# A fused cross-attention and mixture-of-experts kernel: PSUM banks, issue order and small loads rearranged

**Profiler page.** One profiled execution on the slowest core, in us unless ns is written; L12 is line 12 of the kernel. 1 busy time (PEld: TensorE's weight loads), 2 busy tenths in 40 slices (PEclk: granted clock), 3 DMA queues, 4 the chain that ended last, 5 costly groups with the idle time before them and its releaser, 6 DMA issues.

```text
span 404.6 us, 7373 instructions
## 1 busy us (share of the span) xinstructions
PE 364.5 (90%) x2056; PEld 300.9 (74%) x2056; DVE 299.8 (74%) x1087; ACT 208.2 (51%) x597; POOL 221.5 (55%) x284
## 2 busy tenths in 40 slices
PE   2576879798998999999999999898999999999995
PEld 1264668586887888787888888686878878888874
DVE  1377899577785898888867867787775678777666
ACT  3375556364555656555565456454555556534240
POOL 1255444744556465747545564746536664647573
PEclk9999999899999999999999999999999999999999
DMA  6864533242322333332333233332322332200000
GB/s 150 259 193 141 166 96 101 74 121 74 100 96 89 116 98 112 113 112 75 99 108 86 87 100 112 112 113 61 104 86 84 103 101 65 62 27 24 26 26 26
DMA packets 30455, 39.44 MB, mean 97 GB/s; under 512 B 4176, under 2 KB 26416, under 8 KB 30416
## 3 DMA queue, kind: packets, MB, share of 16 engines
q1 hardware_dynamic: 28688, 38.74, 31.8%
q10 hardware_dynamic: 1728, 0.24, 0.4%
HBM read 31.63 MB, written 3.67 MB: 87 GB/s over the span
## 4 chain that ended last, share of the span: by engine, by line
PE 44%; DVE 20%; issue 15%; POOL 12%; ACT 5%; DMA 3%; SPq 0%; DVEq 0%; POOLq 0%; ACTq 0%
PE bank_m L352 21%; PE bank_q L352 6%; PE bank_s L385 6%; DVE wp L694 4%; PE bank_h L429 4%; PE bank_q L420 4%; DVE s_junk L634 3%; DMA x_in<-in_x 3%; POOL o_pair L750 2%; ACT o_act L472 2%; DVE xt L573 2%; POOL rstd L773 2%; PE bank_t L393 1%; DVE f L704 1%; POOL rstd L794 1%
## 5 line engine op out<-in xcount | busy, mean ns | idle before, releaser
L352 PE MATMUL bank_m<-wexp_hi,hT_hi 128*128 128x512 f32 x224 | 94.7, 423 | 13.9 <-DVE xt L573 8.4
L472 ACT ACTIVATE o_act<-bank_m,w 128x256 f32<-128x256 f32 x162 | 67.0, 470 | 56.9 <-PE bank_m L352 56.8
L352 PE MATMUL bank_m<-wexp_lo,hT_hi 128*128 128x512 f32 x224 | 89.0, 397 | 0.0
L352 PE MATMUL bank_m<-wexp_hi,hT_lo 128*128 128x512 f32 x224 | 88.8, 396 | 0.0
L352 PEld LDWEIGHTS bank_m<-wexp_hi,hT_hi 128*128 128x128 f32 x224 | 42.4, 189 | 24.6 <-DVE xt L573 9.9
L385 PE MATMUL bank_s<-cT,qT 128*112 128x375 f32 x128 | 49.3, 509 | 10.2 <-ACT qT L535 10.2
L750 POOL TENSOR_TENSOR o_pair<-o_act 128x512 f32<-128x512 f32 x27 | 35.5, 1315 | 32.2 <-ACT o_act L472 32.2
L429 PEld LDWEIGHTS bank_h<-aT,c_in 125*128 125x128 f32 x384 | 48.0, 192 | 2.7 <-ACT aT L491 0.7
L352 PEld LDWEIGHTS bank_m<-wexp_lo,hT_hi 128*128 128x128 f32 x224 | 42.4, 189 | 10.1
L429 PE MATMUL bank_h<-aT,c_in 125*128 125x112 f32 x384 | 47.9, 274 | 0.3 <-ACT aT L491 0.3
L352 PEld LDWEIGHTS bank_m<-wexp_hi,hT_lo 128*128 128x128 f32 x224 | 42.6, 190 | 6.0
(11 more groups left out here) (88 smaller groups left out, 843.3 us busy)
## 6 DMA issues: line engine op xcount, KB each, us to landing
cT<-in_ctx_t SPq DMA_DIRECT2D x32, 375.0 KB, 3.8
c_in<-in_ctx SPq DMA_DIRECT2D x32, 375.0 KB
x_in<-in_x SPq DMA_DIRECT2D x32, 112.0 KB, 2.3
out_x<-xt SPq DMA_DIRECT2D x28, 128.0 KB, 3.3
wexp<-in_L_ffn_We SPq DMA_DIRECT2D x8, 256.0 KB, 3.7
wqv<-in_L_xattn_W_qv SPq DMA_DIRECT2D x1, 1024.0 KB, 12.2
xt<-x SPq DMA_DIRECT2D x8, 112.0 KB, 2.2
xt<-x SPq DMA_DIRECT2D x8, 96.0 KB, 2.1
```

Of the source, the lines that this page charges most:

```text
L352: mm = pe.matmul(dst, lhs[a], rhs[b], start=first and n == 0, stop=last and n == 2)
L472: ins = act.activation(o_act[t % 2][:, 2 * (u - 1) + j, :], bank_m[n % 2][:, j * D:(j + 1) * D], ACT.Copy, scale=w8[:, t, 2 * u + j:2 * u ...
```

**Timings so far.**

| | before |
|---|---|
| time, median of 3 (lowest to highest) | 407.58 us (407.02 to 408.63) |
| the profiled execution: its time, its span | 406.41 us, 404.6 us |
| TensorE busy | 364.5 us (90%) |
| VectorE busy | 299.8 us (74%) |
| ScalarE busy | 208.2 us (51%) |
| GpSimd busy | 221.5 us (55%) |
| mean granted TensorE clock | 0.996 |
| share of the chain that ended last | TensorE 44%, VectorE 20%, issue 15%, GpSimd 12% |

**Reference program.**

```python
def layer(x, ctx):                       # x (32,112,256), ctx (32,375,256)
    e = layernorm(x)
    Sim = (e @ w1)[:, :, None] + (ctx @ w2)[:, None, :] + einsum('bid,bjd->bij', e * w3, ctx) + b_sim
    A = softmax(Sim, axis=2)
    hq = einsum('bij,bjd->bid', A, ctx)
    batt = softmax(max(Sim, axis=2), axis=1)
    hc = einsum('bi,bid->bd', batt, e)[:, None, :]
    x = x + tanh(g_xattn) * (concat([e, hq, e * hq, e * hc]) @ W_qv + b_qv)
    h = layernorm(x)
    gate = softmax(h @ Wg)               # 8 experts
    top_w = the two largest gates, over their sum
    return x + tanh(g_ffn) * (sum over the two chosen experts of top_w * (h @ We[expert]))
```

**Change tried.**

- Eight idle products of the identity matrix stand at TensorE's start, two more in step -1 and five in step 0; they write the third unit bank, which nothing reads then.
- The expert units rotate through three PSUM banks instead of two. The transposed e and the transposed row maxima share one bank (`bank_er`), and the gate logits go to free columns of `bank_t`.
- TensorE issues the f products after the unit of place 0, the attention product after the transposes, and the unit of place 1 after the logits (up to step B).
- On VectorE the sums with w1, the reciprocal, h, the combined weight, f and the gate's maxima have new places; in step 0 the reciprocal and the shift come ahead of the sum. On ScalarE the copies of the attention product and of f come later, and in step 0 the normalised weights (a_norm) come after qT. On GpSimd the low parts come before the unit of place 2.
- Seven loads of small weights become two, from arrays packed outside the kernel, and ScalarE runs one exponential on a constant at the start.

```diff
 
         ident = sb("ident", [P, P])
-        wsim_cols = sb("wsim_cols", [P, 3 * KD])
-        w1_rows = sb("w1_rows", [L, D])
-        bsim = sb("bsim", [L, 1])
-        gates = sb("gates", [P, 2])
+        cols = sb("cols", [P, 3 * KD + KD * E])
+        rows = sb("rows", [P, 3 + 2 * D])
+        wsim_cols = cols[:, 0:3 * KD]
+        wg = cols[:, 3 * KD:3 * KD + KD * E].rearrange("q (k e) -> q k e", k=KD)
+        gates = rows[:, 0:2]
+        bsim = rows[0:L, 2:3]
+        w1_rows = rows[0:L, 3:3 + D]
+        bqv_rows = rows[0:L, 3 + D:3 + 2 * D]
+        act_zero = sb("act_zero", [1, 1])
+        act_one = sb("act_one", [1, 1])
         tg = sb("tg", [P, 2])
-        bqv_rows = sb("bqv_rows", [L, D])
         tgb = sb("tgb", [L, D])
         wqv = sb("wqv", [P, NF, D])
         wqv_hi = sb("wqv_hi", [P, 2 * KD, D], F32R)
         wqv_lo = sb("wqv_lo", [P, 2 * KD, D], F32R)
-        wg = sb("wg", [P, KD, E])
         wexp = sb("wexp", [P, KD, E, D])
         wexp_hi = sb("wexp_hi", [P, KD, E * D], F32R)
         wexp_lo = sb("wexp_lo", [P, KD, E * D], F32R)
@@ -182,14 +186,15 @@
         bank_s = bank("bank_s")
         bank_t = bank("bank_t")
         bank_q = bank("bank_q")
-        bank_e = bank("bank_e")
+        bank_er = bank("bank_er")
         bank_h = bank("bank_h")
-        bank_r = bank("bank_r")
-        bank_m = [bank("bank_m0"), bank("bank_m1")]
-        LG_COL = 128
-
-        s_small = sem("s_small")
-        s_wsim = sem("s_wsim")
+        bank_m = [bank(f"bank_m{p}") for p in range(3)]
+        MT_COL = KD * L
+        LG_COL = CT * L
+
+        s_cols = sem("s_cols")
+        s_rows = sem("s_rows")
+        s_zero = sem("s_zero")
         s_wqv = sem("s_wqv")
         s_wexp = [sem(f"s_wexp{u}") for u in range(UNITS)]
...
@@ -360,20 +365,27 @@
                         pe.wait_ge(s_hT_lo, t + 1)
                     if t == 0:
                         pe.wait_ge(s_wexp_lo, u + 1)
-                    if n >= 2:
-                        before = divmod(n - 2, UNITS)
+                    if n >= 3:
+                        before = divmod(n - 3, UNITS)
                         if by_dve(*before):
                             pe.wait_ge(s_o_dve, dve_adds(*before))
                         else:
                             pe.wait_ge(s_unit_act, act_units(*before))
                     for k in range(KD):
-                        mm = split_product(bank_m[n % 2][:, :],
+                        mm = split_product(bank_m[n % 3][:, :],
                                            (hT_hi[t % HR][:, k, :], hT_lo[t % HR][:, k, :]),
                                            (wexp_hi[:, k, u * UW:(u + 1) * UW], wexp_lo[:, k, u * UW:(u + 1) * UW]),
                                            k == 0, k == KD - 1)
                     mm.then_inc(s_unit, 1)
 
+
+
+            def idle_products(n):
+                for _ in range(n):
+                    pe.matmul(bank_m[2][:, 0:P], ident[:, :], ident[:, :], start=True, stop=True)
+
             pe.wait_ge(s_ident, 1)
+            idle_products(8)
 
             for s in STEPS:
                 t = front.get(s, -1)
@@ -389,13 +401,14 @@
                     pe.wait_ge(s_a, b + 1)
                     wait(pe, s_aT, b)
                     wait(pe, s_hT, sum(1 for f_ in front if f_ < s))
+                    wait(pe, s_idx, sum(1 for f_ in front if f_ < s))
                     for i in range(CT):
                         mm = pe.transpose(bank_t[0:SP, i * L:(i + 1) * L], a_norm[:, i * SP:(i + 1) * SP], ident[0:L, 0:L])
                     mm.then_inc(s_aT_tr, 1)
                     pe.wait_ge(s_m, b + 1)
                     wait(pe, s_batt, b)
-                    wait(pe, s_idx, sum(1 for f_ in front if f_ < s))
-                    pe.transpose(bank_r[:, 0:L], m[:, b:b + 1].to_broadcast([L, P]), ident[0:L, 0:L]).then_inc(s_mT_tr, 1)
+                    pe.wait_ge(s_qT, min(s + 1, B))
+                    pe.transpose(bank_er[:, MT_COL:MT_COL + L], m[:, b:b + 1].to_broadcast([L, P]), ident[0:L, 0:L]).then_inc(s_mT_tr, 1)
                 if has(s - 2):
                     b = s - 2
                     if b == 0:
@@ -406,29 +419,19 @@
                     for k in range(KD):
                         split_product(bank_q[0:L, 0:D], (hq_hi[:, k, :], hq_lo[:, k, :]),
                                       (wqv_hi[:, k, :], wqv_lo[:, k, :]), k == 0, False)
-                    pe.wait_ge(s_f_hi, b + 1)
-                    pe.wait_ge(s_f_lo, b + 1)
-                    for k in range(KD):
-                        split_product(bank_q[0:L, 0:D], (f_hi[:, k, :], f_lo[:, k, :]),
-                                      (wqv_hi[:, KD + k, :], wqv_lo[:, KD + k, :]), False, False)
                 slot(s, 0)
                 if has(s - 2):
                     b = s - 2
+                    pe.wait_ge(s_f_hi, b + 1)
+                    pe.wait_ge(s_f_lo, b + 1)
+                    for k in range(KD):
+                        split_product(bank_q[0:L, 0:D], (f_hi[:, k, :], f_lo[:, k, :]),
+                                      (wqv_hi[:, KD + k, :], wqv_lo[:, KD + k, :]), False, False)
                     pe.wait_ge(s_eT, b + 1)
                     pe.wait_ge(s_wp, b + 1)
                     for k in range(KD):
                         mm = pe.matmul(bank_q[0:L, 0:D], eT[b % 3][:, k, :], wp[:, k, :], start=False, stop=k == KD - 1)
                     mm.then_inc(s_qv, 1)
-                if has(s - 1):
-                    b = s - 1
-                    pe.wait_ge(s_aT, b + 1)
-                    pe.wait_ge(s_c[b % 2], 16 * (b // 2 + 1))
-                    wait(pe, s_hq_lo, b)
-                    for k in range(KD):
-                        for i in range(CT):
-                            mm = pe.matmul(bank_h[:, k * L:(k + 1) * L], c_in[b % 2][:, i, k * P:(k + 1) * P], aT[:, i, :],
-                                           start=i == 0, stop=i == CT - 1)
-                    mm.then_inc(s_av, 1)
                 if t >= 0:
                     pe.wait_ge(s_h, t + 1)
                     pe.wait_ge(s_aT, min(s, B))
@@ -441,19 +444,33 @@
                     b = s + 1
                     pe.wait_ge(s_e, b + 1)
                     wait(pe, s_qT, b)
-                    for k in range(KD):
-                        mm = pe.transpose(bank_e[:, k * L:(k + 1) * L], e[b % 3][:, k * P:(k + 1) * P], ident[0:L, 0:L])
+                    wait(pe, s_batt, b - 1)
+                    for k in range(KD):
+                        mm = pe.transpose(bank_er[:, k * L:(k + 1) * L], e[b % 3][:, k * P:(k + 1) * P], ident[0:L, 0:L])
                     mm.then_inc(s_eT_tr, 1)
-                slot(s, 1)
+                if s == -1:
+                    idle_products(2)
+                if s == 0:
+                    idle_products(5)
+                if has(s - 1):
+                    b = s - 1
+                    pe.wait_ge(s_aT, b + 1)
+                    pe.wait_ge(s_c[b % 2], 16 * (b // 2 + 1))
+                    wait(pe, s_hq_lo, b)
+                    for k in range(KD):
+                        for i in range(CT):
+                            mm = pe.matmul(bank_h[:, k * L:(k + 1) * L], c_in[b % 2][:, i, k * P:(k + 1) * P], aT[:, i, :],
+                                           start=i == 0, stop=i == CT - 1)
+                    mm.then_inc(s_av, 1)
+                if s > B:
+                    slot(s, 1)
                 if t >= 0:
                     pe.wait_ge(s_hT, t + 1)
-                    wait(pe, s_idx, t)
-                    pe.wait_ge(s_batt, min(s, B))
-                    if t == 0:
-                        pe.wait_ge(s_small, 16 * 6)
-                    for k in range(KD):
-                        mm = pe.matmul(bank_r[:, LG_COL:LG_COL + E], hT[t % 2][:, k, :], wg[:, k, :], start=k == 0, stop=k == KD - 1)
+                    for k in range(KD):
+                        mm = pe.matmul(bank_t[:, LG_COL:LG_COL + E], hT[t % 2][:, k, :], wg[:, k, :], start=k == 0, stop=k == KD - 1)
                     mm.then_inc(s_lg, 1)
+                if s <= B:
+                    slot(s, 1)
                 slot(s, 2)
                 slot(s, 3)
 
@@ -469,18 +486,14 @@
                         act.wait_ge(s_w8, group_of[t] + 1)
                         wait(act, s_o, t - 1)
                     for j in range(2):
-                        ins = act.activation(o_act[t % 2][:, 2 * (u - 1) + j, :], bank_m[n % 2][:, j * D:(j + 1) * D], ACT.Copy,
+                        ins = act.activation(o_act[t % 2][:, 2 * (u - 1) + j, :], bank_m[n % 3][:, j * D:(j + 1) * D], ACT.Copy,
                                              scale=w8[:, t, 2 * u + j:2 * u + j + 1])
                     ins.then_inc(s_unit_act, 1)
 
-            with nc.allow_non_contiguous_dma("small weights as columns"):
-                act.dma_start(wsim_cols[:, :], w_sim.rearrange("(j q) -> q j", q=P)).then_inc(s_wsim, 16)
```

(171 more changed lines are left out.)

5 lines of the change are left out of this document (removed).

**After the run.** Faster: a run takes 5.5% less time than it did.

| | before | after |
|---|---|---|
| time, median of 4 runs each | 407.3 us | 384.63 us (384.08 to 385.18) |
| span of the profiled execution | 404.6 us | 383.4 us |
| TensorE busy | 364.5 us | 364.8 us, 6.2 of them idle products |
| TensorE idle (span less busy) | 40.1 us | 18.6 us |

The ratio of after to before is 0.9449, with a 95% interval of 0.9404 to 0.9493. The kernel became faster by 5.5%, twice what was forecast. TensorE's products overlap, and its busy time counts an overlap once; it is not the sum of the durations, which for the products of the kernel before comes to over 550 us.

A forecast was written before the change was run, and what follows sets the result against it. TensorE was taken to bound the full pipeline, leaving only its idle time, slow start and tail; 8 + 3 + 1.5 = 12.5 us off 407.6 us gave 395 us, said as 397 us for care, range 389 to 404 us.

The forecast's parts named there:

- the third bank: Unit products waiting for evictions: an eviction up to one unit late no longer stops TensorE, some 8 of 14 us saved.
- the new order in the full pipeline: From 200 to 300 us TensorE was taken as busy for 96.50 of 100 us; the sum had no term for reordering there.
- The start: First similarity products: faster pace from idle products, up to 1.3 us each, and qT some 2 us sooner; together about 3 us.
- The end: Last two units after an eviction, 3.07 us: a third bank leaves only one of them there, 1.5 us less.
- The way to the other side: Shared banks add waits in all 32 steps, 0.4 us each, 13 us in all, ending about 410 us; slower: chance 0.07.

**Why the prediction was wrong.**

The gain has two causes of about the same size, and they overlap. The third PSUM bank for the expert units, put alone into the kernel before, took the time from 405.6 to 392.7 us, 13 of some 22 us; it is the largest single part that was measured. All the rest of the change (the new orders, the packed loads, the new step 0, the idle products) without that bank took 12.75 us off, to 392.9 us. The prediction had the sign right and the mechanism of the third bank, an eviction that comes late no longer stops TensorE; it was 12 us short, and the measured 384.6 us lie below its range of 389 to 404 us. Two steps failed: the third bank was put at 8 us, and the new order in the full pipeline was put at nothing.

**The term that was mis-sized: the third bank, put at 8 us.** The prediction took 8 of the 14 us of waits for evictions and let the other 6 come back as other waits, since slower chains of work on VectorE were thought to be close behind. With the bank changes alone, every wait for an eviction went, 13.9 us, and 2.9 us came back: a new wait of 1.5 us for f_lo (the low part of f, formed by GpSimd), 0.8 us more for the gate's maxima and 0.6 us more for qT. So other waits did come back, half as much as was allowed for, and 13 us were gained. Two things had been overlooked.

First, VectorE's lateness was in the main a matter of place and not of load. The longest of those waits, in the kernel before, timeline of VectorE and TensorE:

```profile
71.97 0.87 DVE L694 SCALAR_TENSOR_TENSOR wp<-wqv,hc 128x256 f32<-128x256 f32 x2
...
72.76 0.94 DVE L634 CUSTOM_DVE_ANT_0 s_junk<-e,w_rows 112x256 f32<-112x256 f32 x1
...
74.43 0.99 DVE L573 SCALAR_TENSOR_TENSOR xt<-bank_m,w,xt 128x256 f32<-128x256 f32 x2
...
75.48 0.79 PE L352 MATMUL bank_m<-wexp_hi,hT_hi 128*128 128x512 f32 x1 [2.91 <-DVE xt L573]
```

The eviction stands in VectorE's order behind the combined weight, a sum and three more operations. TensorE had finished the unit that it reads at 70.7 us and the next one at 72.6 us, and then stood still. With the third bank alone VectorE does the same work at nearly the same time, and TensorE no longer notices:

```profile
73.92 0.39 PE L352 MATMUL bank_m<-wexp_lo,hT_hi 128*128 128x512 f32 x1
...
74.15 1.42 PE L385 MATMUL bank_s<-cT,qT 128*112 128x375 f32 x4
...
74.76 0.99 DVE L573 SCALAR_TENSOR_TENSOR xt<-bank_m,w,xt 128x256 f32<-128x256 f32 x2
```

TensorE is in the similarity product before that eviction begins. The product of batch 7 starts at 74.15 us there, and at 78.20 us in the kernel before. The new order points the same way: with two banks and the rest of the change, the waits for evictions fell from 13.9 to 5.2 us.

Second, idle time was not all there was to gain. The prediction held that only TensorE's idle time, the slow start and the tail could be won. With the bank changes alone the span fell by 13.7 us: 10.5 us of TensorE's idle time (40.1 to 29.6 us) and 3.2 us of its busy time (364.5 to 361.3 us), with the same number of products. One piece of that busy time stands behind the wait shown above:

```profile
75.50:78.40 2.90, 2.90 (x7) 2.29 (x8) 0.91 (x6) 0.15 (x1) 1.44 (x3) 0.50 0.38 140
```

The granted clock (third number from the end) was 0.50 in this window of the kernel before, the lower of its two levels (1.2 GHz), after TensorE had been idle for 2.91 us. The six products of the unit took 2.9 us, where six take some 1.5 us at the full level. So this wait cost 2.9 us and 1.4 us more, hidden in busy time. The Trainium skill, in "TensorE: Matmul & The Clock Gate", section "What's actually happening", says that the clock has a half and a full rate, and that the throttled state is the default which activity releases; the trace agrees on the two rates, with these products starting 0.43 us apart after the wait and 0.23 us apart before it. What the rest of the 3.2 us consists of is not shown.

**What was not in the sum at all: the order in the full pipeline.** The prediction priced new orders at the start only, and feared added waits elsewhere. From batch 9 to batch 31 the kernel before takes 249.2 us, the banks alone bring that to 241.9 us, and with the new order of TensorE and ScalarE on top it is 239.0 us, as in the changed kernel (238.7 us). ScalarE's order alone on top of the banks gives 239.8 us. Undoing TensorE's order in the changed kernel cost nothing (384.0 us), and undoing VectorE's nothing beyond the spread (385.1 us). So ScalarE's part brings 2.1 of these 3 us, by one profiled execution of each kernel. The waits of TensorE show where: with the banks alone it was idle for 2.2 us of that stretch, 1.5 us of them for f_lo, and with ScalarE's order for 0.6 us, none for f_lo. ScalarE itself did not wait less: from 110 to 330 us its 35.8 us for the attention product became 35.5 us for the transposes of h. Why f_lo comes in time with that order was not isolated.

**The start, put at 3 us.** The steps were right: the second similarity product started 2.9 us earlier and took 1.52 instead of 2.84 us. But the idle products, from which the prediction took up to 1.3 us on each of the first two, saved 0.2 us on the first; on the second they saved the 1.3 us, and yet without them the kernel took 385.9 us (382.7 to 386.4) where it took 384.6 us with them (384.1 to 385.2), which cannot be told apart. And in step 4 the lead was lost: the similarity product of batch 5 starts at 48.53 us, and at 48.48 us before. TensorE's 5.68 us of waiting there are for h of the first tile, whose rows land late (4.93 us in the chain of waits) and whose operation on VectorE took 2.13 us, where the median is 0.56 us. The packed loads and the new step 0, added to the bank changes, were worth 2.1 us by the medians. Both the banks and the order removed waits between batches 5 and 9, where the changed kernel pulls ahead by 9.2 us. A lead at batch 5 is not kept in full even there: in the changed kernel with TensorE's old order the product of batch 5 starts 4.5 us earlier (44.04 us) and that of batch 9 only 1.1 us earlier.

**The end, put at 1.5 us.** The size was right: the stretch from batch 31 to the end is 1.4 us shorter, of which the banks alone give 1.0 us. The picture was nearly right: of the two last units, which stood in the chain after an eviction, one was to remain there, and none does. With two banks and all else changed, both are still there (3.08 us), so this is the third bank's work; VectorE's evictions of the last units, one after another, fill most of the place.

**The way to the other side.** Shared banks were to add waits at 0.4 us a step. With the bank changes alone TensorE never waited for batt, and the waits for the gate's maxima rose by 0.8 us in all 32 steps together. The rule behind the fear is a real one: the Trainium skill, in "PSUM — Partial Sum Buffer", section "PSUM bank collisions raise a hardware error", has semaphores guard a bank (in full, a bank and a group of 32 partitions) and not an address, so tensors in one bank wait for each other even in separate columns. What happens without such waits no run here shows. In these kernels the waits ended before they were reached, except for 2.6 us for batt in the changed kernel, at the start.

**What adds up, and what stays open.** By medians: 13 us for the banks (405.6 to 392.7), 2.1 more for the loads and step 0 (390.6), or 3.0 more for the order of TensorE and ScalarE (389.7), and 8.0 more for everything (384.6). So some 3 us of the 8 belong to parts that were not run alone (GpSimd's order, VectorE's order on top of the others, the idle products), or to parts helping each other; the kernels of these numbers ran on different chips, on which the kernel before itself differed by 1.6 us. That the parts overlap is shown: all but the third bank takes 12.75 us off, the banks 12.95 us, and together they give 22 and not 26. Which parts of the rest bring its 12.75 us when the bank is missing was not taken apart.

**What to carry to other kernels.**

When a busy engine waits for an eviction that is late because of its place in another engine's fixed order, one more buffer can take away all of that wait (13.9 us here, of which 2.9 us came back elsewhere); look whether the late engine has slack (VectorE was 74% busy) before discounting the gain. Look for a bank by merging tensors whose reads are over long before the next write: that brought as much alone as all the rest of this change did. Gains measured one at a time don't add up when they remove the same waits. And price a wait of TensorE by the products behind it too: if the granted clock falls after it, the slow products are part of its cost and stand in the busy time, not in the idle time.

**What the runs showed of the hardware.**

The granted clock fell to half in waits of the changed kernel as well. Its windows around the wait for batt (2.22 us) and the wait for h (5.68 us); the granted clock is the third number from the end:

```profile
16.00:18.00 2.00, 0.33 (x2) 0.36 (x3) 1.46 (x10) 1.47 (x6) 1.29 (x2) 0.93 0.40 142
18.00:20.00 2.00, 2.00 (x12) 2.00 (x11) 0.33 (x3) 1.89 (x5) 0.96 (x1) 0.50 0.93 278
...
42.00:44.00 2.00, 0.00 (x0) 0.00 (x0) 2.00 (x3) 1.00 (x4) 2.00 (x1) 0.50 0.34 128
44.00:46.00 2.00, 1.54 (x8) 1.54 (x9) 1.89 (x12) 1.43 (x4) 0.25 (x1) 0.50 0.18 69
```

The twelve attention products behind each wait took 2.77 us at the half level (1.2 GHz), and the twelve that start at 25.31 us took 1.50 us, at the full level (2.4 GHz). At the very start the record shows a clock of 1.00 while the four products of the first similarity took 2.61 us against 1.52 us later: there the durations tell the pace, and the record doesn't.

The h of the first tile, for which TensorE waited, took VectorE 2.13 us, against a median of 0.56 us and a mean of 0.78 us, beside a GpSimd operation of 2.34 us, in the changed kernel's timeline:

```profile
41.91 2.34 POOL L770 TENSOR_TENSOR wexp_lo<-wexp,wexp_hi 128x1024 fp32r<-128x1024 f32 x1
...
42.27 2.13 DVE L699 TENSOR_SCALAR h<-xt,mv,rstd 128x256 f32<-128x256 f32 x1
```

VectorE's operation ends 0.15 us after GpSimd's. All ten kernels have this pair: h of the first tile started 0.4 to 1.2 us after the GpSimd operation and took 1.33 to 2.15 us, and it always ended 0.14 to 0.16 us after the GpSimd operation did, which itself took 2.33 to 2.38 us, as it does at its other places, with no h beside it (2.36 us in most). The Trainium skill, in "SBUF — State Buffer", section "Terms", says that VectorE and GpSimd arbitrate for one pair of ports which is locked for a whole instruction, so that the loser blocks; the traces agree, as VectorE's end follows GpSimd's end and not its own start. No run here took the GpSimd operation away.
